# One-hots of two graph layers from an iota held in PSUM, two banks for their phi products, and first indices copied ahead of a barrier

**Profiler page.** One profiled execution on the slowest core, in us unless ns is written; L12 is line 12 of the kernel. 1 busy time (PEld: TensorE's weight loads), 2 busy tenths in 40 slices (PEclk: granted clock), 3 DMA queues, 4 the chain that ended last, 5 costly groups with the idle time before them and its releaser, 6 DMA issues.

```text
span 3017.9 us, 69689 instructions
## 1 busy us (share of the span) xinstructions
PE 2844.9 (94%) x18353; PEld 2300.3 (76%) x18353; DVE 2229.2 (74%) x5843; ACT 1714.1 (57%) x3463; POOL 1848.7 (61%) x1901
## 2 busy tenths in 40 slices
PE   5769999999999988999999989999999899999998
PEld 4657777777777747888888878888888677777776
DVE  5238888888888846676666656666666699999998
ACT  2437877878878863444444434444444466666666
POOL 1057655555555107777777667777777577777772
PEclk9979999999999998999999999999999999999999
DMA  8975655555555327888787778888887688888875
GB/s 261 374 232 154 177 161 162 164 160 163 164 164 164 110 76 213 237 235 234 227 237 231 212 205 234 233 234 231 231 235 224 186 220 220 219 220 218 219 217 152
DMA packets 552627, 619.55 MB, mean 205 GB/s; under 512 B 70802, under 2 KB 445128, under 8 KB 552370
## 3 DMA queue, kind: packets, MB, share of 16 engines
q1 hardware_dynamic: 438808, 467.67, 51.6%
q0 software_dynamic: 61936, 124.72, 16.9%
q10 hardware_dynamic: 51744, 25.70, 2.9%
HBM read 411.58 MB, written 206.21 MB: 205 GB/s over the span
## 4 chain that ended last, share of the span: by engine, by line
POOL 31%; PE 24%; issue 21%; DVE 10%; DMA 5%; ACT 5%; DVEq 1%; POOLq 1%; SPq 1%; ACTq 0%
POOL rows_b L1383 30%; DMA hs_table<-hs_out 4%; PE bank L984 3%; PE bank L1003 3%; DVE fstats L1591 3%; PE bank L995 3%; DVE to_node L1597 3%; PE bank L1013 3%; PE bank L1009 3%; PE bank L989 3%; PE bank L985 3%; DVE pre_b L1603 2%; POOL frows_b L966 1%; ACT fatt_b L1091 1%; ACT rs_b L1087 1%
## 5 line engine op out<-in xcount | busy, mean ns | idle before, releaser
L1383 POOL DMA_INDIRECT rows_b<-y_table,idx_b x1416 | 1362.2, 962 | 608.2 <-issue 416.0
L966 POOL DMA_INDIRECT frows_b<-hs_table,fidx_b x472 | 476.9, 1010 | 466.2 <-DVE fpre_b L1161 222.4
L1603 DVE TENSOR_TENSOR pre_b<-bank,rows_b 128x512 f32<-128x512 f32 x354 | 243.3, 687 | 245.1 <-issue 153.9
L1542 ACT COPY agg_b<-bank 128x424 f32<-128x424 f32 x354 | 182.5, 516 | 418.8 <-PE bank L1493 406.1
L1477 PE MATMUL bank<-psi_dst_s,xt_b 128*128 128x128 f32 x2832 | 381.7, 279 | 29.7 <-DMA xt_b<-xT 14.5
L1485 PE MATMUL bank<-z_b,to_slot 128*128 128x128 f32 x2832 | 387.0, 280 | 15.7 <-DVE pre_b L1603 14.1
L1597 DVE TENSOR_SCALAR to_node<-iota_row,dloc_c,invdeg_c 128x128 f32<-128x128 f32 x1416 | 395.9, 358 | 0.0
L1493 PE MATMUL bank<-to_node,m_b 128*128 128x128 f32 x2832 | 374.4, 275 | 2.4 <-ACT m_b L1549 2.4
L1477 PEld LDWEIGHTS bank<-psi_dst_s,xt_b 128*128 128x128 f32 x2832 | 351.0, 195 | 32.4 <-issue 27.7
L1485 PEld LDWEIGHTS bank<-z_b,to_slot 128*128 128x128 f32 x2832 | 347.0, 193 | 27.4 <-issue 21.0
L1549 ACT ACTIVATE m_b<-pre_b 128x512 f32<-128x512 f32 x354 | 221.7, 626 | 242.5 <-DVE pre_b L1603 241.6
(11 more groups left out here) (157 smaller groups left out, 4645.3 us busy)
## 6 DMA issues: line engine op xcount, KB each, us to landing
dl_b<-dloc_d SPq DMA_DIRECT2D x354, 256.0 KB
xt_b<-xT SPq DMA_DIRECT2D x354, 212.0 KB
xT<-xnew_b SPq DMA_DIRECT2D x236, 212.0 KB
y_table<-yrow_b SPq DMA_DIRECT2D x236, 192.0 KB
fdl_b<-dloc_d SPq DMA_DIRECT2D x118, 256.0 KB, 4.0
xt_in<-in_xT SPq DMA_DIRECT2D x98, 256.0 KB, 4.9
hs_table<-hs_out ACTq DMA_DIRECT2D x98, 256.0 KB, 6.8
fx_b<-in_xT SPq DMA_DIRECT2D x118, 212.0 KB, 3.0
```

The source lines that it names most:

```text
L966: nc.gpsimd.indirect_dma_start(frows_b[:, i.slot(AHEAD), k, :], None, hs_table, bass.IndirectOffsetOnAxis(ap=fidx_b[:, i.slot(AHEAD), k:k ...
L1383: nc.gpsimd.indirect_dma_start(rows_b[:, i.slot(UNROLL), k, :], None, table, bass.IndirectOffsetOnAxis(ap=idx_b[:, i.slot(UNROLL), k:k + 1 ...
L1603: v.tensor_tensor(pre_b[:, j.slot(2), :], wide[1][:, 0:K * D], rows_b[:, j.slot(UNROLL), :, :].rearrange("p k d -> p (k d)"), ALU.add).the ...
```

**Timings so far.**

| engine | busy us in the span | share |
|---|---|---|
| PE (TensorE matmul) | 2844.9 | 94% |
| DVE (VectorE) | 2229.2 | 74% |
| POOL (GpSimd) | 1848.7 | 61% |
| ACT (ScalarE) | 1714.1 | 57% |

**Task.**

```python
deg = segment_sum(ones(E), dst, num_segments=n)
inv_deg = (1.0 / jnp.maximum(deg, 1.0))[:, None]
for l in range(3):
    m = relu(concatenate([x[dst], x[src]], axis=-1) @ psi_w[l] + psi_b[l])
    agg = segment_sum(m, dst, num_segments=n) * inv_deg
    x = relu(concatenate([x, agg], axis=-1) @ phi_w[l] + phi_b[l]) + x
return x @ dp_w + dp_b
```

**Modification.** In layers 0 and 1 both one-hots are compared against an iota that VectorE copies once into bank 7 of PSUM; `to_node` is made by one instruction instead of four and no longer holds the inverse degree, which becomes the scale of the Relu that makes the message, now four instructions instead of one. The phi products of these layers alternate between banks 1 and 6, and the first of them no longer stands behind the wait for the aggregate. The first indices of layers 1 and 2 are copied before the wait for the layer before. Layer 2 otherwise keeps its work.

```diff
-        def slot_one_hot(dve, i, dl_sems, used, made, base, turns):
+        def slot_one_hot(dve, i, dl_sems, used, made, base, turns, last_layer):
...
+            if last_layer:
+                nc.vector.tensor_scalar(to_slot[:, i.slot(2), :], dl_b[:, i.slot(3), :], iota_col[:, 0:1], None,
+                                        ALU.is_equal).then_inc(made, 1)
+            else:
+                nc.vector.tensor_tensor(to_slot[:, i.slot(2), :], dl_b[:, i.slot(3), :], col_p.broadcast_to([WIN, BS]),
+                                        ALU.is_equal).then_inc(made, 1)
...
+        phi_ps = [bank[1], bank[6]]
+        row_p, col_p = bank[7][:, 0:WIN], bank[7][:, WIN:WIN + 1]
...
                 if q.live():
+                    phi_p = bank[1] if last_layer else phi_ps[q.slot(2)]
+                    wait(pe, g_xnew, q.n(base) if last_layer or q.fixed and q.n() < 2 else q.n(base - 1))
+                    nc.tensor.matmul(phi_p[:, 0:BN], phi_x_s[:, l, :], xt_b[:, q.slot(UNROLL), :], start=True, stop=False)
                     pe.wait_ge(g_aggev, q.n(base + 1))
-                    wait(pe, g_xnew, q.n(base))
-                    nc.tensor.matmul(bank[1][:, 0:BN], phi_x_s[:, l, :], xt_b[:, q.slot(UNROLL), :], start=True, stop=False)
-                    nc.tensor.matmul(bank[1][:, 0:BN], phi_agg_s[:, l, :], agg_b[:, q.slot(2), :], start=False, stop=True).then_inc(g_q, 1)
+                    nc.tensor.matmul(phi_p[:, 0:BN], phi_agg_s[:, l, :], agg_b[:, q.slot(2), :], start=False, stop=True).then_inc(g_q, 1)
...
-                    nc.scalar.activation(m_b[:, j.slot(2), :], pre_b[:, j.slot(2), :], ACT.Relu).then_inc(g_m, 1)
+                    if last_layer:
+                        nc.scalar.activation(m_b[:, j.slot(2), :], pre_b[:, j.slot(2), :], ACT.Relu).then_inc(g_m, 1)
+                    else:
+                        for b in range(K):
+                            last = nc.scalar.activation(m_b[:, j.slot(2), b * D:(b + 1) * D], pre_b[:, j.slot(2), b * D:(b + 1) * D], ACT.Relu,
+                                                        scale=invdeg_c[:, bass.ds(j.n(0, K) + b, 1)])
+                        last.then_inc(g_m, 1)
...
-            first_indices(g_idx)
+            if l == 0:
+                v.tensor_copy(row_p, iota_row[:]).then_inc(iota_kept, 1)
+                v.tensor_copy(col_p, iota_col[:]).then_inc(iota_kept, 1)
+                dve.wait_ge(iota_kept, 2)
...
-                    for b in range(K):
-                        last = v.tensor_scalar(to_node[:, j.slot(2), b, :], iota_row[:], dloc_c[:, bass.ds(j.n(0, K) + b, 1)],
-                                               invdeg_c[:, bass.ds(j.n(0, K) + b, 1)], ALU.is_equal, ALU.mult)
-                    last.then_inc(g_node1h, 1)
+                    if last_layer:
+                        for b in range(K):
+                            last = v.tensor_scalar(to_node[:, j.slot(2), b, :], iota_row[:], dloc_c[:, bass.ds(j.n(0, K) + b, 1)],
+                                                   invdeg_c[:, bass.ds(j.n(0, K) + b, 1)], ALU.is_equal, ALU.mult)
+                        last.then_inc(g_node1h, 1)
+                    else:
+                        v.tensor_tensor(to_node[:, j.slot(2), :, :], row_p.unsqueeze(1).broadcast_to([SLOTS, K, WIN]),
+                                        dloc_c[:, bass.ds(j.n(0, K), K)].unsqueeze(2).broadcast_to([SLOTS, K, WIN]),
+                                        ALU.is_equal).then_inc(g_node1h, 1)
...
                     for l in range(LAYERS):
+                        if l:
+                            first_indices(g_idx)
                         begin(dve, 3 + l)
+                        if l == 0:
+                            first_indices(g_idx)
                         layer_vector(dve, l)
```

More of the change, by code:

```diff
@@ L202, in gnn_kernel @@
         iota_made = sem("iota_made")
+        iota_kept = sem("iota_kept")
         const_made = sem("const_made")
@@ L1385, in gather @@
                     bass.IndirectOffsetOnAxis(ap=idx_b[:, i.slot(UNROLL), k:k + 1], axis=0)).then_inc(row_sems[i.slot(UNROLL)], 16)
-        def slot_one_hot(dve, i, dl_sems, used, made, base, turns):
+        def slot_one_hot(dve, i, dl_sems, used, made, base, turns, last_layer):
             dve.wait_ge(dl_sems[i.slot(3)], (i.use(3, 1) + turns[i.slot(3)]) * 16)
             wait(dve, used, i.n(base - 1))
-            nc.vector.tensor_scalar(to_slot[:, i.slot(2), :], dl_b[:, i.slot(3), :], iota_col[:, 0:1], None,
-                                    ALU.is_equal).then_inc(made, 1)
+            if last_layer:
[4 more added lines that the diff above has]
+                                        ALU.is_equal).then_inc(made, 1)
         def first_indices(idx_sem):
@@ L1544, in body @@
                     act.wait_ge(g_q, q.n(base + 1))
-                    nc.scalar.activation(bank[1][:, 0:BN], bank[1][:, 0:BN], ACT.Relu, bias=phi_b_col[:, l:l + 1]).then_inc(g_relu, 1)
+                    phi_p = bank[1] if last_layer else phi_ps[q.slot(2)]
+                    nc.scalar.activation(phi_p[:, 0:BN], phi_p[:, 0:BN], ACT.Relu, bias=phi_b_col[:, l:l + 1]).then_inc(g_relu, 1)
                 if j.live():
@@ L1583, in body @@
                 if i.live():
-                    slot_one_hot(dve, i, dl_in, g_u, g_slot1h, base, uses(3, l))
+                    slot_one_hot(dve, i, dl_in, g_u, g_slot1h, base, uses(3, l), last_layer)
                     dve.wait_ge(g_z, i.n(base + 1))
@@ L1616, in body @@
                     wait(dve, g_y, q.n(base + 1 - UNROLL) if not q.fixed or q.n() >= UNROLL else base)
-                    v.tensor_tensor(xnew_b[:, q.slot(UNROLL), :], bank[1][:, 0:BN], xt_b[:, q.slot(UNROLL), :], ALU.add).then_inc(g_xnew, 1)
+                    v.tensor_tensor(xnew_b[:, q.slot(UNROLL), :], (bank[1] if last_layer else phi_ps[q.slot(2)])[:, 0:BN], xt_b[:, q.slot(UNROLL), :], ALU.add).then_inc(g_xnew, 1)
             walk(dve, body, BATCHES, 7 if last_layer else 3, reach=UNROLL - 1, short=1)
```

**After the run.** The kernel needs nearly the same time, 0.42% less.

The kernel after the change takes 3002.7 us (median of 8 runs, 2995.16 to 3007.73) against 3014.09 us before (8 runs, 3011.25 to 3018.94); the ratio is 0.9958, with a 95% interval of 0.9946 to 0.9969. That is faster by 0.42%, some 9 to 16 us. The forecast was 3010 us, in a range of 2998 to 3022. It gave the largest chance, 0.60, to a time within 0.3% of before; what came is the faster time that it gave 0.26.

What follows compares the result with a forecast made beforehand. GpSimd's gathers, at 5.0 us a batch, were taken to pace layers 0 and 1, with TensorE almost as full. From 3014 us, less 5 (contention), less 1.4 (bank and index copy), plus 2 (Relus), came 3010 us, range 2998 to 3022.

Steps and rivals of the forecast that it cites:

- What paces the layers: Layers 0 and 1: GpSimd's four gathers make 5.0 us a batch, TensorE 4.98 us; the change gives neither less to do.
- contention: Layers 0 and 1: VectorE's SBUF traffic may lengthen gathers, averaging 0.955 and 0.960 us against 0.94 undisturbed; 5 us expected gain.
- upper bound of 16 us: Gathers of layers 0 and 1: 0.0175 us excess x 944 gathers, if VectorE's SBUF traffic causes all of it.
- I expect a third of it, 5 us: Gathers of layers 0 and 1: the share of the 16 us bound that the change was expected to save.
- its other terms, 0.6 us together: Drains and layer starts: -1.4 us for the second phi bank and early index copy, +2 us for the four Relus.
- VectorE's own time is off the path: Layers 0 and 1: VectorE is busy for about 66%, so one comparison replacing four small ones saves nothing by its time.
- ScalarE's four Relus: Layers 0 and 1: 0.63 us becomes up to 1.8 us, message 0.9 to 1.2 us later; counted only in the drains.
- The rival: Layers 0 and 1: later message holds each aggregation product 0.1 us, 236 batches cost 24 us, 3038 us; slower given 0.14.
- +2 us on the Relus: Two drains: the message is ready about 0.9 to 1.2 us later, costing 2 us in all.
- -1.4 us on the second phi bank and the early copy of the indices: Layer ends and starts: the bank shortens a drain by about half a microsecond, the copy each of two starts by 0.19 us.

**Why the prediction was right on the cause and wrong on its size.**

**What paces the layers: right.** The prediction put layers 0 and 1 down to GpSimd's gathers, 0.94 us each and 0.30 us apart, with TensorE just behind at 4.98 us a batch. After the change a layer's 472 gathers take 589.0 us, 4.99 us a batch, and TensorE keeps up.

**What pays: right, and the main cause.** The prediction named contention, as an if: VectorE's work in SBUF lengthens gathers. It is shown. The change takes the held gathers away, 40 and 43 (over 0.98 us, out of 472) in one profile of the kernel before, none after; the two layers go from 594.3 and 594.4 us to 589.0 and 589.1, 10.7 us of the 11.4 us between the two medians. The kernel before with only the iota moved from SBUF to PSUM (and `to_slot` made a tensor_tensor for it) has the same 589.0 us in both layers and runs at 3000.62 us, a ratio of 0.9965 (0.9952 to 0.9978), where the whole change has 0.9958 (0.9946 to 0.9969). With the whole change but the iota in SBUF the held gathers are back, 11 a layer, and the layers take 592 us; so the kind and the number of the instructions do not free the gathers by themselves, and the place of the operand does.

**How much it pays: wrong.** The step that failed is "I expect a third of it, 5 us", out of an upper bound of 16 us. All of the contention came from these comparisons, and the term measured 10.7 us instead of 5. The bound was itself too high by the execution that it was read from: there the median gather was 947 ns; profiled again it was 944, and 0.94 is what a gather takes in every other kernel here. The slow gathers taken one by one would have pointed to the whole of it beforehand: in the kernel before all 43 and 51 of them in layers 0 and 1 overlap a comparison that reads SBUF only, and the 68 and 96 that overlap only sums reading PSUM took 0.96 us at most. The forecast of 3010 us lay within 0.3% of before, and the gain of 0.42% came out larger; the sum had this one term at half its size, and its other terms, 0.6 us together, were small as forecast.

**How a gather is held.** The comparisons that read only SBUF met the gathers at two places. The first is a gather's start. In layer 0 of the kernel before, where `to_slot` is a tensor_scalar of 0.48 us, all 15 gathers that began 0.09 us or more after it had begun, with 0.20 us or more of it left, lost what was left less about 0.13 us: with 0.35 left the gather took 1.16 us instead of 0.94. The 14 that began up to 0.07 us after it lost nothing, and the comparison took up to 0.05 us more instead. With `to_slot` as a tensor_tensor of 0.68 us in SBUF it was the same: with 0.63 left the gather took 1.45 us, and seven that began up to 0.03 us after the comparison lost nothing. The second place is the middle of a gather, and there only the tensor_scalar met it: in the two layers of the kernel before, 10 of 11 gathers lost 0.06 to 0.12 us where `to_slot` began 0.41 to 0.47 us after them, and where it began 0.52 to 0.60 us after them it took 0.60 to 0.67 us itself. Which step of the gather stands behind either place is not shown. The Trainium skill, "SBUF — State Buffer", section "Who interferes with whom", says that a VectorE instruction with at most one SBUF input, outside a two-port mode, does not contend with GpSimd. The trace agrees: 57 gathers began well inside the `to_slot` that reads PSUM, and their mean was 0.944 us.

**Fewer instructions matter less than where they read.** The prediction said VectorE's own time is off the path. So it is: with the four small comparisons kept, but reading PSUM, they take 1.36 us a batch instead of 1.11, and the layer still takes 589.0 us. Where they read SBUF, fusing them may be worth something: two comparisons of 0.68 us in SBUF left 592 us a layer, the five smaller ones 593 to 594 with the same phi banks; the difference is within what two profiles of one kernel differ by.

**ScalarE's four Relus: right.** The prediction had up to 1.8 us for them and no cost in steady state, since TensorE could run later by that much and keep its rate. They take 1.27 us a batch, TensorE waited 2.7 us for the message in the whole run, and the layers with and without them take the same 589.0 us. The rival, 0.1 us lost on every aggregation product and 3038 us, did not come.

**The drains: small, and no better known than they were.** A drain is the time from a layer's last gather to the next layer's first. The prediction put +2 us on the Relus and -1.4 us on the second phi bank and the early copy of the indices. The one-hots with four Relus alone have drains of 17.4 and 17.5 us, those with the single Relu 16.2 and 16.2, so the Relus, with the fused `to_node` beside them, cost about 2.6 us in two drains; the banks and the copy give about 2.5 us back (34.9 us for the one-hots alone, 32.4 for the whole change). But the same kernel before drained layer 1 in 17.0 us in one profile and in 18.9 in another, so neither figure is sure to a microsecond. The banks and the early copy without the new one-hots, with drains of 15.4 and 15.2 us and layers of 593.3 and 593.9, ran at 0.9988 (0.9978 to 0.9997) of the time before. That the whole change and the iota moved alone come out alike fits a cost of the Relus and a gain of the banks that cancel, but that is argued and not shown.

**What to carry to other kernels.**

Where gathers issued by GpSimd pace a stage, look at the spread of their durations, not at the mean: here a median at the minimum with a tail of long ones was another engine's doing, and the timeline named it by what was running when the long ones began. Then try VectorE's SBUF-only instructions beside them with an operand in PSUM, even if each takes longer (`to_slot` went from 0.48 to 0.68 us, as a tensor_tensor), as long as VectorE has idle time; here that edit alone, at 0.9965, had the gain of the whole change, at 0.9958, within their intervals. An excess that can be assigned to a cause before the change should be counted whole, not by a guessed share.

**What the runs showed of the hardware that was not expected.**

A gather that begins inside an SBUF-only VectorE instruction is held by the whole rest of it, less about 0.13 us, and so one long instruction can cost a single gather more than several short ones: in layers 0 and 1 a gather took at most 1.21 us with comparisons of 0.34 to 0.48 us, and 1.46 us with those of 0.68 us. Both kinds did it, but not alike: the tensor_scalar also met a gather 0.4 to 0.6 us after the gather's start, where one of the two lost up to 0.25 us, and the tensor_tensor with two inputs in SBUF did not.

In the kernel before with the iota moved to PSUM a small comparison (128x128) that reads PSUM took 0.400 us in the mean, against 0.353 us from SBUF in layer 2 of the same run, and four in a row 1.36 us against 1.10.
